# Four-layer cross-attention pipeline: the local layer's mask goes through TensorE, and its exponentials through ScalarE head by head

**Profiler page.** One profiled execution on the slowest core, in us unless ns is written; L12 is line 12 of the kernel. 1 busy time (PEld: TensorE's weight loads), 2 busy tenths in 40 slices (PEclk: granted clock), 3 DMA queues, 4 the chain that ended last, 5 costly groups with the idle time before them and its releaser, 6 DMA issues. The chain is left out here.

```text
span 3831.4 us, 118093 instructions
## 1 busy us (share of the span) xinstructions
PE 3590.9 (94%) x45824; PEld 2591.2 (68%) x45824; DVE 3069.5 (80%) x7110; ACT 2346.2 (61%) x5089; POOL 1307.4 (34%) x1898
## 2 busy tenths in 40 slices
PE   4799999999999999999999999999999999999987
PEld 3566777667676667767766677776777666776654
DVE  2687888888888888888888888887888878888763
ACT  1356666666666666666666666666666666666653
POOL 2532443332333333333333244333234333333210
PEclk9999999999999999999999999999999999999997
DMA  2243343454433444434444434344343444444422
GB/s 89 63 102 101 88 104 99 112 122 96 113 90 96 116 112 103 115 87 95 110 112 122 96 101 99 92 124 112 94 122 89 95 110 112 114 104 110 107 67 47
DMA packets 229262, 387.16 MB, mean 101 GB/s; under 512 B 120310, under 2 KB 129384, under 8 KB 228444
## 3 DMA queue, kind: packets, MB, share of 16 engines
q1 hardware_dynamic: 228700, 379.48, 39.9%
HBM read 301.58 MB, written 77.53 MB: 99 GB/s over the span
## 5 line engine op out<-in xcount | busy, mean ns | idle before, releaser
L2022 ACT ACTIVATE prob<-unit 128x400 f32<-128x400 f32 x3072 | 1422.1, 502 | 547.3 <-PE unit L1687 510.9
L2217 DVE TENSOR_REDUCE mx<-rowmax 128x1 f32<-128x481 f32 (+3 forms) x2496 | 1537.6, 649 | 159.7 <-PE rowmax L1647 153.6
L1687 PE MATMUL unit<-q_stack,k_stack 128*128 128x200 bf16 x6144 | 914.3, 254 | 82.7 <-ACT prob L2022 43.2
L1647 PE MATMUL rowmax<-khi,q_rows 128*128 128x481 bf16 (+3 forms) x2496 | 816.2, 373 | 35.3 <-DVE q_rows L2210 19.5
L1687 PEld LDWEIGHTS unit<-q_stack,k_stack 128*128 128x128 bf16 x6144 | 517.6, 99 | 443.7 <-ACT prob L2022 191.4
L1704 PE MATMUL pv_acc<-prob,v_aug 128*9 128x100 f32 x24576 | 669.8, 252 | 2.0 <-ACT v_aug L1993 1.1
L1704 PEld LDWEIGHTS pv_acc<-prob,v_aug 128*9 128x9 f32 x24576 | 497.0, 91 | 166.7 <-issue 115.9
L1647 PEld LDWEIGHTS rowmax<-khi,q_rows 128*128 128x128 bf16 (+1 forms) x2496 | 235.8, 102 | 239.9 <-DVE mx L2217 112.2
L2482 POOL TENSOR_TENSOR kf<-kf,khi 128x481 f32<-128x481 f32 (+1 forms) x192 | 211.8, 1103 | 339.5 <-ACT kf L1980 335.0
L2507 POOL TENSOR_TENSOR wide<-rope_a,rope_b 128x100 f32<-128x100 f32 x256 | 101.5, 397 | 589.4 <-DVE rope_b L2321 586.7
L2524 POOL TENSOR_TENSOR sm<-sm,stat_local 100x468 f32<-100x468 f32 x128 | 123.7, 966 | 285.6 <-DVE stat_local L2338 285.3
(11 more groups left out here) (198 smaller groups left out, 5909.4 us busy)
## 6 DMA issues: line engine op xcount, KB each, us to landing
k_stack<-k_parts SPq DMA_DIRECT2D x1536, 90.2 KB, 3.7
ctxT<-in_ctxT SPq DMA_DIRECT2D x160, 722.0 KB, 4.7
k_parts<-khi SPq DMA_DIRECT2D x64, 361.0 KB, 3.3
k_parts<-kmid SPq DMA_DIRECT2D x64, 361.0 KB, 3.8
k_parts<-klo SPq DMA_DIRECT2D x64, 361.0 KB, 3.9
ctxN<-in_ctx_main SPq DMA_DIRECT2D x32, 704.0 KB
q_stack<-q_parts SPq DMA_DIRECT2D x768, 12.5 KB
q_stack<-mrow SPq DMA_DIRECT2D x128, 0.8 KB
```

Source lines behind the costliest of these rows:

```text
L1647: mm(rowmax[0:w, (n + L) % 2, 0:cw], flat[:, t * P:t * P + w], kpart[L, "hi"][:, at:at + cw], start=True, stop=True).then_inc(*up(f"max{L} ...
L1687: last = mm(unit[:, u % 2, i * 2 * T:(i + 1) * 2 * T], k_stack[:, p, at:at + P], qs[:, 2 * p * T:2 * (p + 1) * T], start=True, stop=True)
L2022: nc.scalar.activation(prob[ring(L, u)][:], unit[:, u % 2, 0:GROUP * T], ACT.Exp, scale=scale).then_inc(*up(f"prob{L}", 1))
L2217: v.tensor_reduce(mx[L][0:w, t, s:s + 1], rowmax[0:w, (n + L) % 2, 0:K_CUTS[s][1]], AX.X, ALU.max).then_inc(*up(f"max{L}_read", 1))
```

**Timings so far.**

| what | value |
|---|---|
| median of 3 runs | 3829.46 us (3827.8 to 3835.3) |
| the profiled execution's own time | 3833.17 us |
| its span in the trace | 3831.4 us |
| mean granted TensorE clock | 0.979 |
| busy, TensorE matmuls (PE) | 3590.9 us, 94% of the span |
| busy, VectorE (DVE) | 3069.5 us, 80% |
| busy, ScalarE (ACT) | 2346.2 us, 61% |
| busy, GpSimd (POOL) | 1307.4 us, 34% |
| one iteration: L2303, once per batch, 25 starts from 592.6 to 3316.5 us | 113.5 us each |

**Reference program.**

```python
scores = einsum('bhid,bhjd->bhij', q, kf) * DH ** (-0.5)
scores = where(mask[None, None], scores, -1e+30)
probs = softmax(scores, axis=-1)
o = einsum('bhij,bhjd->bhid', probs, vf)
attn_out = o.transpose(0, 2, 1, 3).reshape(b, n, HEADS * DH) @ to_out_w
x = x + attn_out
```

**Patch.** The mask becomes a bfloat16 matmul that opens the accumulation of each group's scores in `bank_l`: `mask_rows` (103 x 100, an identity and three rows of ones) against `mask0` (103 x 468), whose last three rows hold the memory key's constant in three bfloat16 parts. VectorE takes the maxima from PSUM and scales them by -1/8. ScalarE takes the exponential of each head from PSUM, with the maximum as its bias, and sums it in the same instruction (`accum_out`). The bank is freed by ScalarE and no longer by VectorE. The subtraction on GpSimd and the sums on VectorE are gone. `PLACES` has new numbers in nearly all its tables, so the streams' pieces interleave in another order on all engines; the numbers are left out here.

```diff
-        ("val0", 2, "act", "local"), ("score0", 4, "dve", "local"), ...
+        ("val0", 2, "act", "local"), ("score0", 4, "act", "local"), ...
...
-        mask0 = sb("mask0", [T, KEYS0])
+        mask0 = sb("mask0", [T + 3, GROUP * KEYS0], BF16)
+        mask_rows = sb("mask_rows", [T + 3, T], BF16)
...
                         bank_free(pe, "score0", g)
+                        mm(bank("score0", g)[0:T, 0:4 * KEYS0], mask_rows[:], mask0[:], start=True, stop=False, skip_group_check=True)
                         for i in range(2):
                             p = 2 * g + i
                             last = mm(bank("score0", g)[0:T, i * 2 * KEYS0:(i + 1) * 2 * KEYS0], qT0[:, p, :],
-                                      kbd0[:, p].rearrange("p j k -> p (j k)"), start=True, stop=True)
+                                      kbd0[:, p].rearrange("p j k -> p (j k)"), start=False, stop=True, skip_group_check=True)
...
                     for g in range(4):
                         yield 34.5 + 2 * g
-                        act.wait_ge(*nth("shifted0", g + 1))
-                        d = sm[:, 4 * g:4 * g + 4, :]
-                        nc.scalar.activation(d, d, ACT.Exp, scale=0.125).then_inc(*up("exp0", 1))
+                        act.wait_ge(*nth("max0", g + 1))
+                        if g == 0:
+                            other(act, "final", "pT3", 3)
+                            was(act, "cross1", "probTs", 4)
+                        s = bank("score0", g)[0:T, 0:4 * KEYS0].rearrange("p (a n) -> p a n", a=4)
+                        for i in range(4):
+                            h = 4 * g + i
+                            last = nc.scalar.activation(sm[:, h, :], s[:, i], ACT.Exp, bias=stat["local"][0:T, 16 + h:17 + h], scale=0.125,
+                                                        accum_out=stat["local"][0:T, 32 + h:33 + h])
+                        last.then_inc(*up("score0_out", 1))
...
                     def group_sums(g):
-                        dve.wait_ge(*nth("exp0", g + 1))
+                        dve.wait_ge(*nth("score0_out", g + 1))
                         r = sta[0:T, 32 + 4 * g:36 + 4 * g]
-                        link(v.tensor_reduce(r, sm[:, 4 * g:4 * g + 4, :], AX.X, ALU.add))
                         v.reciprocal(r, r).then_inc(*up("rsum0", 1))
...
                         dve.wait_ge(*nth("score0", g + 1))
-                        if g == 0:
-                            other(dve, "final", "pT3", 3)
-                            was(dve, "cross1", "probTs", 4)
                         s = bank("score0", g)[0:T, 0:4 * KEYS0].rearrange("p (a n) -> p a n", a=4)
-                        v.tensor_tensor(sm[:, 4 * g:4 * g + 4, :], s, mask0[:].unsqueeze(1).to_broadcast([T, 4, KEYS0]), ALU.add
-                                        ).then_inc(*up("score0_out", 1))
-                        dve.wait_ge(*nth("score0_out", g + 1))
-                        v.tensor_reduce(sta[0:T, 16 + 4 * g:20 + 4 * g], sm[:, 4 * g:4 * g + 4, :], AX.X, ALU.max).then_inc(*up("max0", 1))
+                        m = sta[0:T, 16 + 4 * g:20 + 4 * g]
+                        link(v.tensor_reduce(m, s, AX.X, ALU.max))
+                        v.tensor_scalar(m, m, -0.125, None, ALU.mult).then_inc(*up("max0", 1))
...
                     for n in range(4):
-                        yield 33.8 + 2 * n
-                        pool_eng.wait_ge(*nth("max0", n + 1))
-                        d = sm[:, 4 * n:4 * n + 4, :]
-                        g.tensor_tensor(d, d, by_head(sta[0:T, 16 + 4 * n:20 + 4 * n]), ALU.subtract).then_inc(*up("shifted0", 1))
                         if n:
                             yield 35.2 + 2 * n
                             normalised(n - 1)
```

More of the change, by code:

```diff
@@ L83 @@
         ("xn", 1, "dve", "local"), ("pool_ms", 1, "dve", "local"), ("mem", 1, "dve", "local"), ("qk", PAIRS, "dve", "local"),
-        ("val0", 2, "act", "local"), ("score0", 4, "dve", "local"), ("probT0", 4, "act", "local"), ("oT0", 2, "act", "local"),
+        ("val0", 2, "act", "local"), ("score0", 4, "act", "local"), ("probT0", 4, "act", "local"), ("oT0", 2, "act", "local"),
         ("out0", 1, "dve", "local"), ("fx0", 1, "dve", "local"), ("ffa", 1, "dve", "local"), ("ffg", 1, "dve", "local"),
@@ L135 @@
                 [4.187, 9.266, 11.03, 11.959, 14.846, 17.733, 20.621, 23.508, 26.395, 29.282, 32.169, 35.056,
-                 37.332, 39.608, 41.402, 43.196, 45.324, 47.373, 50.317, 52.035, 53.754, 55.472, 57.713, 59.954,
-                 65.464, 66.287, 68.329, 71.375]),
+                 37.332, 39.608, 43.13, 47.503, 51.876, 56.249, 57.967, 59.686, 61.404, 63.123, 65.364, 67.604,
+                 73.115, 73.937, 75.98, 79.026]),
         },
@@ L141 @@
                 [2, 29, 31, 34.5, 36.5, 38.5, 40.5, 41, 43, 45, 47, 49, 51, 68],
-                [6.857, 36.661, 38.938, 43.198, 44.991, 47.119, 49.185, 49.746, 51.464, 53.183, 54.901, 57.142,
-                 59.383, 70.371]),
+                [6.857, 36.661, 38.938, 41.764, 46.137, 50.51, 54.882, 57.396, 59.115, 60.833, 62.552, 64.793,
+                 67.033, 78.022]),
         },
@@ L149 @@
                 [2.816, 3.939, 8.431, 8.521, 9.964, 10.835, 11.728, 14.07, 16.958, 19.845, 22.732, 25.619, 28.506,
-                 31.393, 34.28, 40.684, 42.478, 43.848, 44.606, 45.891, 46.655, 47.941, 49.836, 63.73, 64.093,
-                 65.216, 65.953, 67.786, 69.829, 70.878, 72.938]),
+                 31.393, 34.28, 40.881, 45.254, 46.032, 49.627, 50.404, 54, 54.777, 56.249, 71.38, 71.744, 72.867,
+                 73.603, 75.437, 77.479, 78.528, 80.589]),
         },
@@ L154 @@
             "local": (
[3 rows of a table removed]
+                [3, 5.5, 8, 14, 16, 18, 20, 22, 24, 26, 28, 37.2, 39.2, 41.2, 42.5, 60],
+                [3.299, 8.626, 10.195, 14.846, 17.733, 20.621, 23.508, 26.395, 29.282, 32.169, 35.056, 46.252,
+                 50.625, 54.998, 56.469, 72.227]),
         },
@@ L166 @@
                 [0.2, 12, 50, 58],
-                [1.2, 2.057, 5.945, 15.088]),
+                [1.2, 2.057, 5.945, 17.005]),
             "stacks1": (
                 [77.7, 89.1, 100.5, 111.9],
-                [23.952, 27.552, 31.152, 34.752]),
+                [25.359, 28.959, 32.559, 37.011]),
             "maxima1": (
                 [19.85, 32, 44.15, 56.3],
-                [38.352, 48.234, 56.844, 64.594]),
+                [36.411, 46.185, 54.059, 60.807]),
         },
@@ L177 @@
                 [8, 9, 45, 47, 49, 52, 54, 56],
-                [0, 0.792, 7.457, 10.188, 12.914, 16.885, 20.083, 22.137]),
+                [0, 0.792, 7.457, 10.188, 14.422, 17.926, 20.248, 22.335]),
             "local": (
@@ L196 @@
                 [0.6, 46, 48, 50, 53, 55, 57],
-                [0.488, 8.99, 11.718, 14.445, 19.157, 21.446, 23.533]),
+                [0.488, 8.99, 11.718, 16.362, 19.557, 21.644, 23.731]),
             "local": (
                 [2, 29, 31, 34.5, 36.5, 38.5, 40.5, 41, 43, 45, 47, 49, 51, 68],
-                [6.857, 35.016, 36.828, 41.088, 43.001, 45.067, 47.133, 47.693, 49.528, 51.246, 53.051, 55.373,
-                 57.291, 66.378]),
+                [6.857, 32.787, 34.599, 37.425, 41.037, 44.559, 48.081, 50.147, 51.417, 52.687, 53.957, 55.519,
+                 57.08, 65.636]),
         },
@@ L223 @@
             "local": (
[3 rows of a table removed]
+                [3, 5.5, 8, 14, 16, 18, 20, 22, 24, 26, 28, 37.2, 39.2, 41.2, 42.5, 60],
+                [3.299, 8.626, 10.195, 16.552, 20.861, 22.268, 23.676, 25.651, 27.649, 29.647, 31.645, 41.152,
+                 44.675, 48.197, 49.668, 60.549]),
             "prep1": (
                 [13, 47, 49, 51],
[1 row of a table removed]
+                [3.849, 10.745, 13.651, 17.96]),
         },
@@ L238 @@
                 [0.2, 12, 50, 58],
-                [1.2, 3.762, 49.618, 57.418]),
+                [1.2, 9.35, 40.876, 48.076]),
             "cross1": (
                 [14],
-                [8.626]),
+                [8.75]),
+            "stacks1": (
+                [77.7, 89.1, 100.5, 111.9],
+                [53.685, 57.285, 60.885, 84.498]),
             "maxima1": (
                 [19.85, 32, 44.15, 56.3],
[L245 to L248, removed]
+                [64.485, 65.085, 79.002, 83.298]),
             "keys2": (
                 [105],
-                [78.026]),
+                [65.685]),
         },
         "tensor": {
[3 rows of a table added]
             "cross1": (
@@ L294 @@
                  45.35, 50, 66, 69, 72, 73.8, 75.6, 77.4, 78.2, 79.7, 81.2, 82.7, 87],
[8 rows of a table removed]
[5 rows of a table added]
             "local": (
                 [2, 29, 31, 34.5, 36.5, 38.5, 40.5, 41, 43, 45, 47, 49, 51, 68],
-                [6.857, 33.491, 36.205, 40.597, 42.825, 46.027, 47.561, 50.099, 52.165, 53.471, 54.741, 56.845,
-                 58.406, 80.935]),
```

(134 more changed lines are left out.)

**Outcome.** Change in run time: +6.2%.

| what | before | after |
|---|---|---|
| median | 3830.12 us (3827.8 to 3835.3, 4 runs) | 4068.11 us (4060.34 to 4072.61, 4 runs) |
| the profiled execution's own time | 3833.17 us | 4070.12 us |
| its span | 3831.4 us | 4068.3 us |
| mean granted clock | 0.979 | 0.952 |

The ratio is 1.0618 (95% interval 1.0603 to 1.0634): 238 us slower, where 63 us were forecast, and outside the range.

A forecast was written before the change was run, and what follows sets the result against it. The prediction took TensorE, 96.5% busy, to bound the loop: 3829 us plus 45 us for the mask matmuls plus 19 us for ScalarE's exponentials and the longer hold of `bank_l` gave 3893 us, range 3835 to 3945 us.

The forecast's parts named there:

- the case for a faster kernel: Lighter VectorE and new order close 2.2 us of TensorE's idle time per iteration, 70 us: about 3804 us; chance of faster 0.15.
- Work added to TensorE is paid nearly in full: Loop on TensorE: four added mask matmuls per batch cost 1.4 us, 45 us over 32 batches.
- About 4 us of TensorE's idle time per iteration: Loop on TensorE: only about 4 us of 113.5 us are idle; relieving VectorE or GpSimd helps only by ending such waits.
- ScalarE's price: Local softmax: 5.1 us more ScalarE work per batch, mostly in idle time; delayed exponentials and longer `bank_l` hold cost 19 us.
- VectorE's relief: Local softmax: masking add and sums leave VectorE, a tiny scaling comes, 4.4 us less per batch, mostly off the path.

**Why the prediction was wrong.**

**What the forecast left out.** The forecast, 63 us slower, went through the instructions of the softmax and put the new order of all streams at nothing, or counted it as a gain in the case for a faster kernel. This step failed: the largest cause of the measured 238 us that the runs show is in that order. SyncE issued three 25 KB stores behind four loads of about 700 KB, the last store landed 8.1 us after its issue, VectorE waited 4.2 us for it, and TensorE 3.3 us for VectorE, in the iteration looked at (3.0 us in the mean of 24), with some 4 us at half clock behind it. With the stores put back ahead of the loads, nothing else changed, the kernel took 3960.4 us instead of 4068.1: 108 of 238 us. The old instructions in the new order show the same wait (63.9 us in 24 iterations). The Trainium skill, "DMA: Bandwidth & Descriptors", section on queues, rings and completion order, says that on each DMA engine descriptors of a ring are consumed in order; the trace agrees: behind the loads the last store took 8.1 us to land, ahead of them it took 1.6 us.

**Work added to TensorE is paid nearly in full, because TensorE bounds the loop.** This step failed too. The mask matmuls were put at 45 us. They were sized well, 376 ns each by the trace against 0.37 us, but leaving them out, with the stores in place, gave 16 us in all, and in the loop at most some 6 us of the 41 that they take there. TensorE's busy share of 96% was no proof that its throughput is the limit: the 27 iterations without them took 3143.2 us, for 3142.1 with them. Part of the return may be hidden in the clock: (1 - granted clock), summed over 2900 us, grew by 12 us without them.

**About 4 us of TensorE's idle time per iteration are all that there is to win or lose.** The share hid a second account, the clock. The forecast had no term for it; the granted clock was 0.99 in the loop before and 0.96 after. Over 27 iterations of the loop, 195 us longer than before, TensorE idles 68 us more and is busy 127 us more. The missing clock below is (1 - granted clock), summed from 500 to 3400 us. The Trainium skill, "TensorE: Matmul & The Clock Gate", part 1, says that the clock follows how busy TensorE has been lately and that its two levels are 1.2 and 2.4 GHz. The trace agrees after the 3.3 us wait (0.50 for some 4 us). The second low stretch comes with TensorE busy by the profile, behind 32 matmuls of 8 columns. With the stores in place the clock fell within 5 us of their start in 18 of 25 iterations; with eight matmuls of 384 columns added among them, in 6 of 25, and the missing clock fell from 71.7 to 46.1 us of 2900. In the kernel before, where other work stands around the same 32 matmuls, it fell that early in none of 25. Why it falls there is not shown.

**ScalarE's price.** The four exponentials and their reads were put at 1.9 us per group of heads. An exponential of 117 columns takes 363 ns, not 0.27 us, and a read 210 ns, but each read overlaps the next exponential: the starts are 0.34 us apart, 1.5 us per group. They keep ScalarE busy for 188.1 us in all, where the old exponentials took 75.7: 3.5 us more per batch and not 5.1. (ScalarE as a whole was busy for 74 us more.) What this costs TensorE was put at 19 us, through the longer hold of `bank_l` and the exponentials of the cross attentions that stand behind. The waits for `bank_l` grew from 4.1 to 13.3 us over the launch, and those for the other exponentials fell from 33.5 to 23.1 us between 500 and 3400 us, so in the kernel as changed the term does not show as waits. It depends on the order: with the stores in place TensorE idles 12 us less in those 27 iterations than in the kernel before, while the new instructions in an old order, shifted only where they must be, took 4084 us with 147 waits for the cross attentions' exponentials (50 before).

**VectorE's relief.** Forecast at 4.4 us less per batch, measured at 4.9 (2443.8 for 2576.8 us busy in 27 iterations). The other case, 3804 us by way of shorter waits, did not come about: it needed 70 us less idle time, and with the stores in place it was 12 us less. No run tries the relief by itself.

**What stays open.** With the stores in place 130 us are left. 17 of them are at the end and 27 in the fill. Of the fill's, 8.6 us lie ahead of the first batch's `xnT` (39.3 for 30.7 us), and the old instructions in the new order don't show them. The traces place them in the set-up: the table with the mask is now 228.5 KB instead of 45.7, SyncE's issues behind it take longer, and the last loads of the set-up are issued 9.6 us later. Before:

```profile
16.84 1.52 SPq L1328 DMA_DIRECT2D kbd<-in_pm_k  x2
```

After:

```profile
26.41 1.35 SPq L1330 DMA_DIRECT2D kbd<-in_pm_k  x2
```

The forecast had no term for this, and no run tries it by itself, nor the end and the rest of the fill. The 81 us of the loop are more busy time, not idle time. The missing clock, 71.7 for 23.9 us of 2900, and the mask matmuls, at most 41 us, could make it up, but the run without the mask didn't return its share, so the split isn't settled. How the instructions would do in an order of their own without these faults wasn't tried.

**What to carry to other kernels.**

A change that brings a new static order is two changes: read the issue order of the DMA queue first, and look for a small store that someone waits for behind loads that nobody needs soon. A busy share of 96% on TensorE proves neither a bound nor a full clock; sum the granted clock as a term of its own. And an order is tuned to its instructions: each of the two with the other's partner took over 4080 us here, so a run of one half alone prices the mismatch, not the half.

**What the runs showed of the hardware.**

- The granted clock fell to 0.50 with TensorE's busy share at 1.00 in the 3 us before, behind 32 matmuls of 8 columns. With the stores in place it fell within 5 us of their start in 18 of 25 iterations, and with eight matmuls of 384 columns among them in 6 of 25.
- Behind four loads of 704 to 722 KB a 25 KB store landed after 8.1 us; issued ahead of them, after 1.6 us.
- An accumulator read (210 ns) behind an exponential of 117 columns (363 ns) overlaps the next exponential: four pairs start 0.34 us apart.
- A maximum over 468 columns takes 641 ns from PSUM and from SBUF alike.
